# B of the last two chunks broadcast from memory, their step input in a PSUM bank, the skip term as transposes, and a new loop order

## The edit

Chunks 0 and 1 get B as before. The rows of B of chunks 2 and 3 are stored to memory once and loaded back broadcast over the partitions, into `bb` in SBUF. The du of these chunks is computed by VectorE instead of GpSimd, into the third of the banks that the drives used; the drives of these chunks take turns in the other two. The skip term is no longer a matmul with a diagonal matrix of D_skip: GpSimd scales xc by D_skip (`skip_input`), and TensorE transposes that. `W_dt`, `b2` and the routing weights are padded with zeros to more partitions, so that three small matmuls use more rows. Two more matmuls on zeros stand in the head (`fill`). GpSimd adds 10 pairs of products instead of 14 before TensorE sums them. All tables of steps have other numbers (most of them are left out below).

```diff
+FILL = [1, 1]
...
- 'pe_conv1': 9,
- 'pe_conv2': 10,
- 'pe_conv3': 12,
- 'pe_gate0': 4,
- 'act_silu': 4,
- 'pe_gate1': 16,
- 'pe_xdbl': 16,
- 'dve_xdbl': 25,
- 'pe_dt': 21,
- 'act_soft': 10}
-LEAD = {0: 7, 1: 3, 2: 2, 3: 1}
-DECAY = {1: 10, 2: 58, 3: 93}
-TURN_B1 = {'pe': 28, 'act': 32}
-STEP_INPUT = {1: 24, 2: 35, 3: 36}
-POOL_ADDS = {0: [1, 1, 0, 0, 0, 0, 0, 0],
- 1: [0, 1, 0, 1, 0, 0, 1, 1],
- 2: [1, 1, 0, 1, 0, 1, 1, 0],
- 3: [1, 1, 0, 0, 1, 0, 0, 0]}
-
-BEHIND = {0: {'pe_sum': 3,
+ 'pe_conv1': 5,
+ 'pe_conv2': 9,
+ 'pe_conv3': 13,
+ 'pe_gate0': 2,
+ 'act_silu': 3,
+ 'pe_gate1': 13,
+ 'pe_xdbl': 13,
+ 'dve_xdbl': 23,
+ 'pe_dt': 23,
+ 'act_soft': 10,
+ 'pool_skip': 19}
+LEAD = {0: 7, 1: 3, 2: 1, 3: 1}
+DECAY = {1: 14, 2: 59, 3: 92}
+TURN_B1 = {'pe': 26, 'act': 28}
+STEP_INPUT = {1: 25, 2: 29, 3: 45}
+POOL_ADDS = {0: [0, 1, 0, 1, 0, 0, 0, 0],
+ 1: [1, 1, 0, 1, 1, 0, 0, 0],
+ 2: [0, 1, 0, 0, 1, 1, 0, 0],
+ 3: [0, 1, 0, 0, 0, 1, 0, 0]}
...
+    FROM_MEMORY, PARTS, VB_LATER = 2, 2, 2
...
-        wdt = sb("wdt", [RANK, DI])
+        wdt = sb("wdt", [C_ROW + NST, DI])
...
-        b2s = sb("b2s", [E, D])
+        b2s = sb("b2s", [P, D])
...
+        xcd = sb("xcd", [P, NH, T])
         gz = sb("gz", [P, NCH, DI])
-        xd = sb("xd", [XR, T], F32R)
+        xd = sb("xd", [XR, FROM_MEMORY * P], F32R)
         xdc = sb("xdc", [C_ROW + NST, T])
         delta = sb("delta", [P, NH, T])
-        du = sb("du", [P, NH, T])
+        du = sb("du", [P, NH, FROM_MEMORY * P])
...
+        bb = sb("bb", [P, NCH - FROM_MEMORY, NST, P])
...
-        wrT = sb("wrT", [E, T])
+        wrT = sb("wrT", [P, T])
...
+        b_dram = nc.dram_tensor("b_dram", [NCH - FROM_MEMORY, NST, P], F32, kind="Internal").ap()
...
+        du_later = vb_flat[VB_LATER][:, :].rearrange("p (k h t) -> p k h t", k=2, h=NH)
...
+        def drive_bank(c, p):
+            i = NP * c + p
+            return vb[i % VB] if c < FROM_MEMORY else vb[(i + 1) % VB_LATER]
...
+            def store_b():
+                sp.dma_start(b_dram.rearrange("c n t -> n c t"),
+                             xdc[RANK:RANK + NST, FROM_MEMORY * P:T].rearrange("n (c t) -> n c t", t=P)).then_inc(b_stored, 16)
+
+            def load_b(c):
+                if c == FROM_MEMORY:
+                    sp.wait_ge(b_stored, 16)
+                for part in range(PARTS):
+                    ns = slice(part * NST // PARTS, (part + 1) * NST // PARTS)
+                    sp.dma_start(bb[:, c - FROM_MEMORY, ns, :].rearrange("p n t -> p (n t)"),
+                                 b_dram[c - FROM_MEMORY, ns].rearrange("n t -> (n t)").partition_broadcast(P)
+                                 ).then_inc(b_loaded[c - FROM_MEMORY][part], 16)
...
             store_c(1)
             load_c(1)
+            store_b()
             load_w1(1)
             load_w2(0)
+            load_b(2)
             load_c(2)
             load_w2(1)
+            load_b(3)
             load_c(3)
...
-            def skip_weights():
-                pool.wait_ge(late_copied, 1)
+            def skip_input(g):
+                if g == 0:
+                    pool.wait_ge(late_copied, 1)
+                pool.wait_ge(xc_ready, NH * (g + 1))
                 for h in range(NH):
-                    last = pool.tensor_scalar(diag[:, h, :], ident[:, :], late_cols[:, DSC + h:DSC + h + 1], None, ALU.mult)
-                last.then_inc(diag_made, 1)
+                    last = pool.tensor_scalar(xcd[:, h, group(g)], xc[:, h, group(g)], late_cols[:, DSC + h:DSC + h + 1], None,
+                                              ALU.mult)
+                last.then_inc(skip_scaled, 1)
...
-                for k in range(1, NCH):
+                for k in range(1, FROM_MEMORY):
                     if STEPS * c + s == STEP_INPUT[k]:
                         step_input(k)
+                if c == 0 and s == PREPARE["pool_skip"]:
+                    skip_input(1)
...
+            def fill(k):
+                pe.wait_ge(idle_zeroed, 1)
+                for _ in range(FILL[k]):
+                    pe.matmul(hpsum[0][:, 0:P], idle[:, 0:P], idle[:, 0:P], start=True, stop=True)
...
+                if c < 2:
+                    pe.wait_ge(skip_scaled, c + 1)
                 if c == 0:
-                    pe.wait_ge(diag_made, 1)
                     pe.wait_ge(xnT_ready, 2)
                 else:
                     pe.wait_ge(gated, c)
                 for h in range(NH):
-                    pe.matmul(ypsum[:, h * P:(h + 1) * P], xc[:, h, span(c)], diag[:, h, :], start=(h == 0), stop=False,
-                              skip_group_check=True)
+                    pe.matmul(ypsum[:, h * P:(h + 1) * P], xcd[:, h, span(c)], ident[:, :], is_transpose=True, start=(h == 0),
+                              stop=False, skip_group_check=True)
...
             x_dbl(0)
+            fill(0)
             first_step()
+            fill(1)
...
-                            if VB <= ahead < NP * NCH:
+                            if VB <= ahead < NP * FROM_MEMORY:
                                 spread_b(ahead // NP, ahead % NP)
                         others(c, 4 * p + q)
-                        if q == 1 and p == 1 and c == 0:
-                            pe.wait_ge(idle_zeroed, 1)
+                        if q == 3 and p == 2 and c == 0:
                             skip(c)
                         if q == 3 and p == 1 and c > 0:
                             skip(c)
-                        if c > 0 or p > 1:
+                        if c > 0 or p > 0:
                             keep_busy(STEPS * c + 4 * p + q)
...
+            dve.memset(wdt[:, :], 0.0).then_inc(step_zeroed, 1)
...
+            dve.memset(b2s[:, :], 0.0).then_inc(bias_zeroed, 1)
+            dve.memset(wrT[:, :], 0.0).then_inc(route_zeroed, 1)
...
-                n = P if g == 0 else REST
+                n = P if g == 0 else (FROM_MEMORY - 1) * P
+                to = span(0) if g == 0 else slice(P, FROM_MEMORY * P)
...
+            def step_input(c):
+                dve.wait_ge(scan_done, NP * FROM_MEMORY - 1)
+                dve.wait_ge(delta_ready, NH)
+                dve.tensor_tensor(du_later[:, c - FROM_MEMORY, :, :], delta[:, :, span(c)], xc[:, :, span(c)], ALU.mult
+                                  ).then_inc(du_ready, 1)
...
-                dve.wait_ge(b_filled, i + 1)
-                v = vb[i % VB][:, :, :, :]
-                dve.tensor_tensor(v, du[:, :, span(c)].unsqueeze(1).broadcast_to([P, 2, NH, P]),
-                                  v[:, :, NH - 1, :].unsqueeze(2).broadcast_to([P, 2, NH, P]), ALU.mult).then_inc(drive_done, 1)
+                v = drive_bank(c, p)[:, :, :, :]
+                if c < FROM_MEMORY:
+                    dve.wait_ge(b_filled, i + 1)
+                    step, b = du[:, :, span(c)], v[:, :, NH - 1, :]
+                else:
+                    if p % (NP // PARTS) == 0:
+                        dve.wait_ge(b_loaded[c - FROM_MEMORY][p // (NP // PARTS)], 16)
+                    dve.wait_ge(scan_done, i - VB_LATER + (0 if i == NP * FROM_MEMORY else 1))
+                    step, b = du_later[:, c - FROM_MEMORY, :, :], bb[:, c - FROM_MEMORY, 2 * p:2 * p + 2, :]
+                dve.tensor_tensor(v, step.unsqueeze(1).broadcast_to([P, 2, NH, P]),
+                                  b.unsqueeze(2).broadcast_to([P, 2, NH, P]), ALU.mult).then_inc(drive_done, 1)
...
+                        if i == NP * FROM_MEMORY:
+                            for k in range(FROM_MEMORY, NCH):
+                                step_input(k)
...
```

More of the change, by code:

```diff
@@ L16 @@
 EXP_LN_TABLES, SILU_TABLES, SOFTPLUS_TABLES = "natural_log_exp_and_others", "silu_and_others", "softplus"
[L19 to L22, removed]
+FILL = [1, 1]
+KEEP = {7: 1,
+ 13: 1,
+ 14: 3,
  16: 3,
[L24 to L33, removed]
- 42: 1,
[L35 to L41, removed]
- 52: 4,
[L43 to L46, removed]
+ 17: 1,
+ 18: 4,
+ 20: 2,
+ 21: 2,
+ 26: 1,
+ 28: 2,
+ 38: 3,
+ 40: 2,
+ 41: 5,
+ 42: 1,
+ 43: 4,
+ 44: 6,
+ 45: 6,
+ 46: 2,
+ 47: 5,
+ 48: 4,
+ 49: 2,
+ 50: 6,
+ 51: 3,
+ 52: 4,
+ 53: 2,
+ 54: 2,
+ 55: 2,
+ 56: 5,
+ 58: 1,
+ 59: 5}
 DT_ROW, C_ROW, LOW_ROW = 0, 32, 64
@@ L54 @@
 PREPARE = {'pe_conv0': 0,
- 'pe_conv1': 9,
- 'pe_conv2': 10,
- 'pe_conv3': 12,
- 'pe_gate0': 4,
- 'act_silu': 4,
- 'pe_gate1': 16,
- 'pe_xdbl': 16,
- 'dve_xdbl': 25,
- 'pe_dt': 21,
- 'act_soft': 10}
-LEAD = {0: 7, 1: 3, 2: 2, 3: 1}
-DECAY = {1: 10, 2: 58, 3: 93}
-TURN_B1 = {'pe': 28, 'act': 32}
-STEP_INPUT = {1: 24, 2: 35, 3: 36}
-POOL_ADDS = {0: [1, 1, 0, 0, 0, 0, 0, 0],
[3 rows of a table removed]
-BEHIND = {0: {'pe_sum': 3,
-     'gate': 4,
-     'pe_turn_y': 5,
-     'act_turn_y': 2,
+ 'pe_conv1': 5,
+ 'pe_conv2': 9,
@@ new lines @@
+ 'pe_conv3': 13,
[12 more added lines that the diff above has]
+POOL_ADDS = {0: [0, 1, 0, 1, 0, 0, 0, 0],
[3 rows of a table added]
+BEHIND = {0: {'pe_sum': 1,
+     'gate': 4,
+     'pe_turn_y': 2,
+     'act_turn_y': 1,
+     'pe_out': 6,
+     'resid': 6,
```

(135 more changed lines are left out.)

## What the kernel has to compute

```python
xz = xn @ W_in
xi, z = jnp.split(xz, 2, axis=-1)
...
xc = jax.nn.silu(xc)          # after a causal convolution of 4 taps per channel
x_dbl = xc @ W_xp
dt_lo, Bm, Cm = jnp.split(x_dbl, [DT_RANK, DT_RANK + D_STATE], axis=-1)
delta = jax.nn.softplus(dt_lo @ W_dt + dt_bias)
A = -jnp.exp(A_log)

def step(h, inp):
    dt_t, B_t, C_t, u_t = inp
    dA = jnp.exp(dt_t[..., None] * A)
    h = h * dA + (dt_t * u_t)[..., None] * B_t[:, None, :]
    y = jnp.einsum('bdn,bn->bd', h, C_t)
    return (h, y)
...
y = jnp.transpose(ys, (1, 0, 2)) + xc * D_skip
y = y * jax.nn.silu(z)
return y @ W_out
...
# the experts, after a router that keeps the top two of eight
for e in range(NUM_EXPERTS):
    h = jax.nn.relu(flat_x @ W1[e] + b1[e])
    y = h @ W2[e] + b2[e]
    final_output = final_output + y * w[:, None]
...
x = x + _layernorm(_L0_attn_ref(_layernorm(x), ...))
x = x + _layernorm(_L0_ffn_ref(_layernorm(x), ...))
```

## Baseline

| | |
|---|---|
| time, median of 3 runs | 134.57 us (134.56 to 134.59) |
| time of the profiled execution | 134.7 us |
| its span on the slowest core | 132.7 us (the eight cores: 129.7 to 132.7) |
| PE busy | 115.3 us, 87% |
| ACT busy | 98.5 us, 74% |
| DVE busy | 91.3 us, 69% |
| POOL busy | 76.0 us, 57% |
| share of PE in the chain that ended last | 62% |
| moved by DMA | 10.12 MB |

### Its profile

How to read it: one execution, slowest core, us unless ns; L and a number is a source line. 1 busy time by engine, 2 the same in 40 slices (tenths; PEclk the granted TensorE clock), 3 DMA queues, 4 the chain that set the end, 5 groups by cost and what they waited for, 6 DMA issues and landing times.

```text
span 132.7 us, 2645 instructions; the slowest of 8 cores (129.7 to 132.7 us)
## 1 busy us (share of the span) xinstructions
PE 115.3 (87%) x817; PEld 100.3 (76%) x817; DVE 91.3 (69%) x238; ACT 98.5 (74%) x337; POOL 76.0 (57%) x124
## 2 busy tenths in 40 slices
PE   0517989999896989999999999899999899999980
PEld 0306747575565579999989899899999789999970
DVE  2294578276878869998789999969989524242252
ACT  3367799957897489997869999838999427709831
POOL 4027706976295967999708999972898600530000
PEclk9999999999999999999999999999999999999999
DMA  2650288400498979104500000000000000000001
GB/s 70 114 159 0 58 231 213 179 0 10 82 249 238 328 246 382 64 5 123 193 5 2 2 0 20 0 0 5 0 0 5 20 0 2 0 7 0 0 0 40
DMA packets 6397, 10.12 MB, mean 76 GB/s; under 512 B 1528, under 2 KB 3184, under 8 KB 6384
## 3 DMA queue, kind: packets, MB, share of 16 engines
q1 hardware_dynamic: 5964, 9.83, 25.2%
q10 hardware_dynamic: 420, 0.14, 0.4%
HBM read 9.67 MB, written 0.29 MB: 75 GB/s over the span
## 4 chain that ended last, share of the span: by engine, by line
PE 62%; DVE 14%; issue 8%; ACT 6%; POOL 4%; DMA 4%; SPq 1%; DVEq 0%; POOLq 0%
PE opsum L943 15%; PE hpsum L927 13%; PE ypsum L864 7%; DMA xs<-in_L_attn_x 4%; PE work L747 3%; PE hpsum L778 3%; PE vb L840 3%; PE ypsum L943 3%; PE vb L927 3%; DVE vb L1080 2%; DVE hst L1094 2%; PE work L806 2%; DVE stc L1013 2%; PE work L889 1%; PE opsum L795 1%
## 5 line engine op out<-in xcount | busy, mean ns | idle before, releaser
L531 POOL TENSOR_TENSOR pring<-hst,cb 128x512 f32<-128x512 f32 x32 | 40.8, 1276 | 10.3 <-DMA cb<-c_dram 6.7
L633 ACT ACTIVATE aring<-delta,Amat 128x127 f32<-128x127 f32 x128 | 41.0, 396 | 0.0
L1094 DVE TENSOR_TENSOR_SCAN hst<-aring,vb 128x512 f32<-128x512 f32 x32 | 38.8, 1213 | 1.1 <-ACT aring L633 1.1
L681 ACT ACTIVATE hb<-hpsum,b_cols 128x128 f32<-128x128 f32 x112 | 31.6, 380 | 1.4 <-PE hpsum L927 1.0
L927 PE MATMUL hpsum<-xft,w 128*128 128x128 f32 x224 | 30.3, 280 | 0.0
L943 PE MATMUL opsum<-w,hb 128*128 128x128 f32 x224 | 30.1, 278 | 0.1
L943 PEld LDWEIGHTS opsum<-w,hb 128*128 128x128 f32 x224 | 27.2, 192 | 0.4 <-issue 0.2
L927 PEld LDWEIGHTS hpsum<-xft,w 128*128 128x128 f32 x224 | 27.1, 192 | 0.4
L1080 DVE TENSOR_TENSOR vb<-du,vb 128x512 f32<-128x512 f32 x32 | 21.9, 688 | 4.2 <-PE vb L840 3.7
L1153 DVE SCALAR_TENSOR_TENSOR acc<-opsum,wr,acc 128x128 f32<-128x128 f32 x28 | 9.7, 345 | 10.7 <-PE opsum L943 6.8
L864 PE MATMUL ypsum<-ident,pring 128*128 128x128 f32 x100 | 15.8, 276 | 0.0
(11 more groups left out here) (139 smaller groups left out, 147.9 us busy)
## 6 DMA issues: line engine op xcount, KB each, us to landing
cb<-c_dram SPq DMA_DIRECT2D x8, 512.0 KB, 6.2
w<-in_L_ffn_W SPq DMA_DIRECT2D x2, 1024.0 KB, 9.9
conv_raw<-in_L_attn_conv_w SPq DMA_DIRECT2D x1, 512.0 KB, 5.0
out_x<-xo SPq DMA_DIRECT2D x4, 64.0 KB, 1.5
xs<-in_L_attn_x SPq DMA_DIRECT2D x1, 192.0 KB, 4.8
win<-in_L_attn_W_in ACTq DMA_DIRECT2D x1, 128.0 KB, 2.7
wz<-in_L_attn_W_in SPq DMA_DIRECT2D x1, 128.0 KB, 4.9
wout<-in_L_attn_W_out SPq DMA_DIRECT2D x1, 128.0 KB
```

Of the source, the lines that this page charges most:

```text
L531: pool.tensor_tensor(pring[:, i % RP, :, :, :], hst[:, 2 * p:2 * p + 2, :, :], cb[:, c % CBUF, 2 * p:2 * p + 2, :].unsqueeze(2).broadcast_ ...
L633: act.activation(aring[:, i % RA, s, h, 1:P], delta[:, h, c * P + 1:(c + 1) * P], ACT.Exp, scale=Amat[:, h, n:n + 1]).then_inc(exp_done, 1)
L681: last = act.activation(hb[:, i % HID, f, :], hidden_bank(c, e)[:, f * P:(f + 1) * P], ACT.Relu, bias=b1_cols[:, u:u + 1])
L1094: dve.tensor_tensor_scan(hst[:, 2 * p:2 * p + 2, :, :].rearrange("p s h t -> p (s h t)"), aring[:, i % RA, :, :, :].rearrange("p s h t -> ...
```

## Measured

The edit cost 0.71% of the run time.

The changed kernel took 135.98 us (median of 6 runs) beside 134.56 us for the kernel before: the ratio is 1.0071, interval 1.0036 to 1.0106. It is slower by 0.7%, or some 1 us.

What follows compares the result with a forecast made beforehand. The prediction took TensorE as the bound from 50 us on, VectorE close behind. Gains of 2.4 us in the tail and 0.5 us from boundaries and head, less 0.7 us on VectorE, made 2.2 us: 132.4 us, range 130.6 to 134.4.

Steps and rivals of the forecast that it cites:

- The granted clock is full there, so what can be won is work, not speed.: From 50 us on: the clock is already full, so the gain must come from less work; no size of its own.
- From 50 us on the kernel is bound by TensorE, with VectorE close behind.: Three stretches between 50 and 90 us: TensorE busy 9.1 to 10 of 10 us, VectorE 8.2 to 9.7.
- TensorE, freed earlier, should do these before 111 us: Tail after the last chunk's turn: some 2.4 us of its 17.1 us are earlier leftovers, to be done before it.
- 0.5 us from boundaries and a denser head.: Chunk boundaries and head: later chunks' drives no longer wait for a spread, and the head is denser; 0.5 us gained.
- By half a drive about 0.35 us each, 0.7 us: VectorE takes over two step inputs, each costing about half a drive; 0.7 us lost.
- The net 2.9 us of TensorE's work: TensorE's net saving from B's spreads and the skip term, less eight transposes returned: about 2.9 us, not all on the path.
- The strongest way to end slower: Broadcasts delay C or expert weights, or VectorE's new operations and loop order open gaps: 135.3 us; chance of slower 0.13.

## Afterwards

### Why the prediction was wrong

The prediction was 132.4 us, faster; measured were 135.98 us, slower by 0.7%. The main cause of the measured outcome is TensorE's granted clock: the new order of the head leaves breaks on TensorE, and the clock fell to its lower level (0.50) for some 3.4 us, at about 33 us on five of the eight cores in the profiled execution and at about 27 us on a sixth; the slowest core of eight sets the time. With three matmuls on zeros added in the head, and nothing else changed, the kernel took 134.27 us and was 0.5% faster than the kernel before. That is still 1.9 us above the forecast, and this part of the miss has another cause: work taken off TensorE from 50 us on does not bring the end forward.

- **"The granted clock is full there, so what can be won is work, not speed."** True of 50 us and later in the kernel before, and still true after. But the prediction never asked whether the new order would keep it full in the head, and named no way to end slower by it. One fall makes a core 1.0 us longer (132.6 against 131.65 us on average), and the cores with the lowest mean clock (0.973), which set the time in three of four runs, are 2.5 us longer.
- **"From 50 us on the kernel is bound by TensorE, with VectorE close behind."** This is the step that failed. Busy shares of 9.1 to 10 of 10 us said that TensorE was full, not that it was what the end waited for. With the spreads of the last two chunks cut to a quarter of one matmul each in the kernel before, and nothing added, the ratio was 0.9991 (0.9959 to 1.0023).
- **"TensorE, freed earlier, should do these before 111 us" (2.4 us from the tail).** An engine runs its program in order. The tables put 18 blocks behind the turn of the last chunk, 16 of its own and two from before (1.8 us, not 2.4), and with TensorE unloaded there were 18 still, in a tail of 17.0 us. Only the table can move a block; the change's new table moved one, and the tail went from 17.1 to 16.0 us. But the tail also began later, at 112.47 us at full clock with the matmuls on zeros added, before at 111.78 us.
- **"0.5 us from boundaries and a denser head."** At full clock, with the matmuls on zeros added, the gate of chunk 0 came at 38.8 us on average of the cores and at 39.5 us on the last of them, before at 39.0 and 40.1 us: 0.2 to 0.7 us for the head, paid for with the clock. The boundaries gave nothing: from this gate to that of the last chunk a core needs 66.4 to 67.4 us, before 65.4 to 65.9 us. (With the head's old steps and old matmuls on zeros under the new later tables the kernel took 136.88 us, but 2.0 us of that are one wait, as three of the old matmuls on zeros stood ahead of an output projection that the new tables have a step later.) The new head puts the last part of the convolution and the second gate projection next to each other, where TensorE waits 0.8 to 2.2 us for ScalarE; this is one of the two breaks whose filling kept the clock full, and the other, of 0.5 us, is before the turn of the first biases.
- **"By half a drive about 0.35 us each, 0.7 us" for VectorE's step inputs.** Mis-sized: the two took 1.45 us. Leaving them out at full clock gave 0.9 us.
- **The net 2.9 us of TensorE's work** fits the busy time, which fell from 115.3 to 112.0 us, though two matmuls on zeros of 512 columns fewer are part of this fall. The drives kept their length (688 against 685 ns), and B was early enough: no drive waited for it.
- **The strongest way to end slower** named VectorE's two operations, delayed C and gaps of the new order. B from memory alone, under the old tables, took 137.42 us, 2.7 us more than the kernel before, at full clock. Its slowest core lost 1.88 us to the two step inputs and 1.1 us to one more VectorE operation, which took 1.45 us in place of 0.33 us beside GpSimd's products and kept TensorE waiting; C of chunk 1 was waited for 4.3 us in place of 1.4 us. Ten sums on GpSimd instead of fourteen made no difference that could be measured.

The sum, in medians of the trials: B from memory +2.7 us; with the rest of the change, but the old steps and matmuls on zeros in the head, +2.2 us, of which 2.0 us are the one wait that this mixture makes; with the new head at full clock -0.4 us; with the falls of the clock, which is the change, +1.4 us (by the ratios +2.3, +1.9, -0.7 and +1.0 us). B from memory wins nothing by itself. In the new order of the loop it cannot be left out: with the spreads put back there, the kernel took 149.23 us, as TensorE stood up to 2.8 us at a time waiting for a scan to leave a bank, and its clock fell. Whether another order with the spreads would do as well as the new one, no run shows.

That the clock is granted by recent activity is what the Trainium skill says too (TensorE: Matmul & The Clock Gate, "What's actually happening": the default state is throttled, and activity releases the throttle). Its table ties the fall to an idle TensorE; here the clock fell on a TensorE that was busy for 2.86 and 2.80 of the two stretches of 3 us before, with no break longer than 1.03 us, so for this case the measurement decides. What decides between core 1, which fell, and core 4, which did not though its first break was longer (1.42 us against 1.03 us), no run here shows.

### What to carry to other kernels

A high busy share doesn't make an engine the bound: before you price work taken off it, leave that work out of the kernel as it stands, waits and all, and see whether the end moves. In a kernel whose engines run fixed programs, freed time moves nothing ahead; only a new order does, and a new order must be looked at for breaks on TensorE, core by core, since the slowest of eight cores pays for the clock. Matmuls on zeros that fill a break of a microsecond can be worth more than they cost.

### What the runs showed of the hardware

- A multiplication of 128x512 on VectorE took 672 to 718 ns with one operand in PSUM and the other in SBUF or PSUM, and 681 to 1676 ns (943 ns on average on the slowest core) with both in SBUF, in a kernel whose GpSimd multiplies from SBUF for much of that time:

```profile
L1143 DVE TENSOR_TENSOR vb<-du,bb 128x512 f32<-128x512 f32 x16 | 15.1, 943 | 0.0
L1143 DVE TENSOR_TENSOR vb<-du,vb 128x512 f32<-128x512 f32 x16 | 10.9, 685 | 4.8 <-PE vb L887 4.7
```

  The Trainium skill (SBUF — State Buffer, "SBUF: two separate sides") has the rule: a VectorE operation with two SBUF inputs and a GpSimd operation that reads SBUF exclude each other on a shared pair of ports. The trace agrees: with the step inputs written into SBUF by GpSimd, so that both operands of the drives lay in SBUF, the kernel took 141.9 us in place of 134.27 us. Some of these 7.6 us are falls of the clock. The two step inputs of the change also read both operands from SBUF; 1.45 us for two of 256 elements is of the same kind, but no run tested them apart. With B from memory alone they took 1.83 to 1.88 us, and the operation of the final residual there took 1.44 to 1.46 us on seven cores and 0.35 us on the eighth.
- The granted clock fell to 0.50 after breaks of 1.03 and 0.50 us on one core, after 0.79 and 0.51 us on another, and stayed full after breaks of 1.77 and 0.50 us and of 1.42 and 0.50 us on two more cores in the same execution. Whether a core falls can't be read from the length of a break alone.
- The clock at its lower level makes a matmul on zeros of 512 columns 1.98 us long in place of 1.12 us.
